# Another assignment of PSUM banks to the products of a fused macaron block, with the order of the work kept

## The edit

The letters, and with them the order of the work, stay. A digit behind a letter now gives the first bank of each product other than gate, up, down and weighted values, whose banks stay as they were: scores and maxima take the couple that begins there in every stretch, and so do transposes, q/k and v; the others take one bank. In attention, scores and maxima share the couples 0-1, 2-3 and 6-7, bank 5 takes the single ones, and bank 4 stays with the weighted values. A couple of maxima is always read by one instruction and released once. What each product waits for is now worked out from the last use of its banks, and only those semaphores are waited for. The core of the diff, with one of the plans cut:

```diff
-        EARLY, EDGE = 5, P // 2
+        EDGE = P // 2
...
-            pair_bank.append(0 if k < EARLY else 2 * ((k - EARLY + 1) % 2))
...
+        COUPLED = ("scores", "max", "transpose", "qk", "v")
...
         PLAN = (
...
-            "semsspmsspppsmsemsspmssmessmpsmppsmsessmpmsspmssppmessmessmpmsspmpp",
...
+            ("s6e5m7s0s2pm5s0s2ppps0m2s6e5m0s2s6pm0s2s6m0e5s2s6m0ps2m6pps0m6s2e5s0s6m2pm0s6s2pm6s2s0ppm6e5"
+             "s0s2m6e5s0s2m6pm0s2s6pm2pp"),
...
-                    if kind in SLOTTED and stretch == "ffn":
-                        at, turn = ((4, 5), (6, 7))[turn], 1 - turn
+                    if kind in COUPLED:
+                        at = (first_bank, first_bank + 1)
                     elif kind in SLOTTED:
-                        at = tuple(5 + (ring + a) % 3 for a in range(2 if kind == "max" else 1))
-                        ring += len(at)
+                        at = (first_bank,)
+                    elif kind in ("gate", "up"):
+                        at = (u % 2 + 2 * (kind == "up"),)
+                    elif kind == "down":
+                        at = (u[0] % DOWN_BANKS,)
+                    elif kind == "pv":
+                        at = (PV_BANK,)
...
+        emptied = {m: ("residual", 2 + m) for m in range(TPC)}
         for kind, n, u, at in order:
             before.append(dict(seen))
+            if kind in ("gate", "up", "down", "scores", "pv") or kind in SLOTTED:
+                counts = {}
+                for b in at:
+                    if b in emptied:
+                        by, count = emptied[b]
+                        counts[by] = max(counts.get(by, 0), count)
+                free_at.append(counts)
...
-                    if in_two(kind, at):
-                        for a in range(2):
-                            dve.tensor_reduce(m_part[:, r, part, col + 8 * a:col + 8 * a + 1], bank(at[a], width),
-                                              AX.X, ALU.max).then_inc(s_slot_read, 1)
-                    else:
-                        dve.tensor_reduce(m_part[:, r, part, col:col + 9:8], both[:, :, 0:width],
-                                          AX.X, ALU.max).then_inc(s_slot_read, 1)
+                    dve.tensor_reduce(m_part[:, r, part, col:col + 9:8], both[:, :, 0:width],
+                                      AX.X, ALU.max).then_inc(s_slot_read, 1)
...
-                if same_bank[b] >= 0:
-                    pe.wait_ge(s_p, same_bank[b] + 1)
-                pe.wait_ge(s_resid, 1 + (had["downs"] if pair_bank[b] else (had["downs"] - 1) // TPC * TPC + 2))
-                dst = [bank(pair_bank[b] + a, CT - q0) for a in range(2)]
+                dst = [bank(b, CT - q0) for b in at]
...
+            def banks_free(counts):
+
+                if "slot" in counts:
+                    pe.wait_ge(s_slot_read, counts["slot"])
+                if "probs" in counts:
+                    pe.wait_ge(s_p, counts["probs"])
...
```

More of the change, by code:

```diff
@@ L176, in macaron_block @@
         W_BANKS = 3
+        PV_BANK, DOWN_BANKS = 4, 4
         GROUP_AT = (0, 1, 1, 1, 3, 3, 6, 6, 12, 12, 12, 14, 16, 16, 18, 20, 22, 26, 26, 27, 28, 29, 29, 31, 31, 31)
@@ L198, in macaron_block @@
         NGRP = NG * NCH
-        EARLY, EDGE = 5, P // 2
+        EDGE = P // 2
         first_pairs = [2 * first_step[NG * c] for c in range(NCH)]
-        pair_bank = []
-        for b in range(2 * len(steps)):
-            k = b - max(f for f in first_pairs if f <= b)
-            pair_bank.append(0 if k < EARLY else 2 * ((k - EARLY + 1) % 2))
-        same_bank = [max([k for k in range(b) if pair_bank[k] == pair_bank[b]], default=-1) for b in range(2 * len(steps))]
         causal = []
@@ L226, in macaron_block @@
         PLAN = (
-            "nffffftfffqqfvffffffffnffffffffmmfmmfffmmffmmmftffffmfmmfmmfmmffmmfmfffmfmmfmmf",
-            ("nmmffffmmmftffmqqvfffnffmmfmmfmmffmmmfffmfmmffmmfmmffmmfmmffmmfmfmmffmmtffmfmmffmmfmmffmmfmf"
-             "mmsfsmmffmmsffmsmf"),
-            "semsspmsspppsmsemsspmssmessmpsmppsmsessmpmsspmssppmessmessmpmsspmpp",
[L231 to L244, removed]
+            ("nffffft4fffq4q6fv4ffffffffnffffffffm4m6fm4m6fffm4m6ffm4m6mft4ffffm5fm2m6fm2m4fm2m4ffm4m6fmff"
+             "fm5fm0m4fm0m4f"),
@@ new lines, in macaron_block @@
+            ("nm6m4ffffm4m6mft4ffm5q6q4v6fffnffm4m6fm4m6fm4m6ffm4m6mfffm5fm4m6ffm4m6fm4m6ffm4m6fm4m6ffm4m6"
+             "fm4fm6m4ffm6mt4ffm7fm2m4ffm2m4fm2m4ffm6m4fm0fm4m6s0fs4m0m6ffm0m4s6ffm0s4mf"),
+            ("s6e5m7s0s2pm5s0s2ppps0m2s6e5m0s2s6pm0s2s6m0e5s2s6m0ps2m6pps0m6s2e5s0s6m2pm0s6s2pm6s2s0ppm6e5"
+             "s0s2m6e5s0s2m6pm0s2s6pm2pp"),
+            ("nfc5c4fffc5fmc4ffm5m6m4fm6fm4m6fc5fm6m4fc7c5fc4fc5fc5c4fc5t6fm4fm6q4q6fnv4m6ffm4m6ffm4m6ffm4"
+             "m6mft4ffm7fffm2m4fm6fm2fm4m6fm0m4fm6fm0s4m6fs0m4m6fm0fm4m6s0fs4m0m6f"),
@@ new lines, in macaron_block @@
+            ("s0m6ps2m0pm6s2s0pm6s2s0m6pm2s0s6pms0s2m5m6s0ps2s0m6s2pps0m6e5s0s2m6pm0s6m2s0m2s6pm0s2s6pm0s2"
+             "s6m2ps0s6m2ps0m6s2s0m2ps6m0pps2s6m0e5s2s0m6pm2s6s0m2ps6m0s2ps6m0ps2s6m0e5s2s6m0pps2s6m0pps2"
+             "s6m0me5pm7s0s2m5e7s0m5ps2m0s6e5s2m0s6pm2m0s6s2m0pm6s2s0pm2s0s6pm0pp"),
+            ("fm4m6ffnc5ffc5c4fc5m6fc5fc5m6fm4fc7c5fm6m4fc7c5fc4m6fm4m6ffm4m6fm4fc7t4fm6mfq4q6nv4fm7ffm4m6"
+             "ffm4m6ft4ffffm2m4fm6m2fm4fm2m6ffm4m6s0fm4m0fm6fs0m4m6fs0m4fm6m0s4fm6fm0s4m6m"),
@@ new lines, in macaron_block @@
+            ("s2s0ps2s6m5m0ps2s0m6ps2m6pm0s2s6pm0s2ps6m0s2pm6s0m2s6m2s0pm6s0s2ps0m2s6s0s6m2ps0m6s2pps0m6s2"
+             "pm0s6s2m0ps6m0s2ps6m0pm2s6s0pm2s6s0m2pm6s0s2pm6s0pm2s6s0e5m2s6s0ps6m0s2s6ps2m0pps6m2s0e5s6m2"
+             "s0ps6m2s0ps6m2s0pm6s2s0pps2s6mm5e5s0m2ps6s0m2ps6m2ps0s6m2ps0m6s2e5s0s2m6ps0m2s6pm2ps0m6s2ps0"
+             "m6s2e5s0m6s2ps0pm2s6s0pm2s6e5m0s2s6pm2s0pm6s2s0m6pm2s0s6pm2s0ps6m0s2s6m2s6ppp"),
+            ("fm4m6fffm4m6ffm4m6ffc5c4fc5fc5c4fm6fc5fc5c4ffm4m6ffm4m6ffc5c4fmc5c4nffm5ffm4m6ffm4t6fffm2m4f"
+             "fffm2m4ffm4m6s0fm4m0s6ffm0m4s6ffm0s6m4ff"),
@@ new lines, in macaron_block @@
+            ("s0m6ps2s0m6e5s2m6s0ps2m6ps0s2m6pm0s6ps2m0s6ps2m0s6m2s0ps6m2s0ps6m2s0pm6s2ps0m6s2ps0m6ps2m0s6"
+             "ps2m0s6s2s6s2m0ms6ps2pps0m5m6s2ps0m6s2ps0m6s2ps0m6s2ps0m6ps2m0s6ps2m0m6s0m6s2ps0m6s2pm0s6pm2"
+             "s0s6pm2s0s6m2ps0s6m2ps0m2s6m2s0ps6m0s2ps6s2m0s6ppm2s0s6ps0m2s6pm0s2s6e5s0m2s6ps0m2ps6m0s2ps6"
+             "m0s2m6s0ps2m6s0ps2m6s0m2s6ps0m2s6ps0m2s6ps0s2pmm5s6s0ps2s6ps0s2ps0pps2s6e5s0s2ps6ps0s2ps6s0p"
+             "s2ps6s0e5s2ps0s6e5s2s0ps6ps2s0e5s6s2ps0ps6s2ps0ps2s6ps0s2ppp"),
@@ L245, in macaron_block @@
+            "fc5fffc5c4ffc5ffffc5fffc5fc5c4fffc5c4fc5c4nfffffffft4ffffffffffffffff",
             "ffffffffffffffffffffffffffffffffffffffffffffffff",
@@ L277, in the_order @@
             for (stretch, k), plan in zip(MAIN, PLAN):
-                turn, ring = 0, 0
                 if stretch == "ffn":
@@ L283, in the_order @@
                         order.append(("resume", k, None, None))
-                for letter in plan:
+                for i, letter in enumerate(plan):
+                    if letter.isdigit():
+                        continue
                     kind, n, u = next(queues[letter])
+                    first_bank = int(plan[i + 1]) if plan[i + 1:i + 2].isdigit() else None
                     at = None
-                    if kind in SLOTTED and stretch == "ffn":
-                        at, turn = ((4, 5), (6, 7))[turn], 1 - turn
+                    if kind in COUPLED:
+                        at = (first_bank, first_bank + 1)
                     elif kind in SLOTTED:
-                        at = tuple(5 + (ring + a) % 3 for a in range(2 if kind == "max" else 1))
-                        ring += len(at)
+                        at = (first_bank,)
[5 more added lines that the diff above has]
+                        at = (PV_BANK,)
                     order.append((kind, n, u, at))
@@ L299, in macaron_block @@
         written = {(kind, n): k + 1 for k, (kind, n, _, _) in enumerate(slots) if kind != "max"}
[L302 to L312, removed]
+        place = written
         def products_of(n, u):
@@ L319, in macaron_block @@
                      for n in HOSTED}
-        before, seen = [], {"pairs": 0, "groups": 0, "downs": TPC, "slots": 0, "low": 0, "projected": 0}
+        before, seen = [], {"pairs": 0, "groups": 0, "downs": TPC, "slots": 0, "projected": 0}
+        free_at = []
+        emptied = {m: ("residual", 2 + m) for m in range(TPC)}
         for kind, n, u, at in order:
             before.append(dict(seen))
+            if kind in ("gate", "up", "down", "scores", "pv") or kind in SLOTTED:
[5 more added lines that the diff above has]
+                free_at.append(counts)
+            else:
+                free_at.append(None)
             if kind == "scores":
                 seen["pairs"] += 1
+                emptied[at[0]] = emptied[at[1]] = ("probs", seen["pairs"])
+            elif kind == "gate":
```

(111 more changed lines are left out.)

## What the kernel has to compute

```python
def attn(x):      # qkv, causal softmax, output projection
    qkv = einsum('bsd,od->bso', x, w_project)          # split into q, k, v, 16 heads of 16
    att = einsum('bhqd,bhkd->bhqk', q, k) / sqrt(16)
    att = softmax(where(causal, -1e9, att))
    out = einsum('bhqk,bhkd->bhqd', att, v)
    return einsum('bsd,od->bso', out, w_out)

def ffn(x):       # MLP width 2048
    gate, up = x @ Wg.T, x @ Wu.T
    return (gelu(gate) * up) @ Wd.T

x = x + 0.5 * ffn(layernorm(x))
x = x + attn(layernorm(x))
x = x + 0.5 * ffn(layernorm(x))
```

## Baseline

| | before |
|---|---|
| median of three runs | 927.32 us |
| span of the profiled execution | 925.8 us |
| TensorE (PE) busy | 904.9 us, 98% |
| VectorE (DVE) busy | 634.0 us, 68% |
| ScalarE (ACT) busy | 473.2 us, 51% |
| GpSimd (POOL) busy | 297.3 us, 32% |
| maxima read from two banks at once (L979) | 211 instructions, 210.4 us |
| maxima read from one bank (L976) | 218 instructions, 128.4 us |
| exponentials (L655) | 320 instructions, 267.2 us |

### Profiler output for the unedited kernel

How to read it: one execution, slowest core, us unless ns; L and a number is a source line. 1 busy time by engine, 2 the same in 40 slices (tenths; PEclk the granted TensorE clock), 3 DMA queues, 4 the chain that set the end, 5 groups by cost and what they waited for, 6 DMA issues and landing times.

```text
span 925.8 us, 16132 instructions
## 1 busy us (share of the span) xinstructions
PE 904.9 (98%) x6259; PEld 400.1 (43%) x6259; DVE 634.0 (68%) x1044; ACT 473.2 (51%) x640; POOL 297.3 (32%) x510
## 2 busy tenths in 40 slices
PE   7999999999999999999999999999999999999998
PEld 5556445544544454323445322234532222345445
DVE  7995346768879877888977887788777771352221
ACT  3562342133257332787332598873359999741340
POOL 4767362233136430132513011143301101433240
PEclk9999999999999999999999999999999999999999
DMA  8000060051000050000015000000000000000000
GB/s 281 1 1 1 1 114 1 1 100 17 1 2 1 1 107 9 1 1 2 1 46 69 25 1 2 2 1 1 1 24 2 1 1 2 1 1 1 24 1 23
DMA packets 19819, 20.24 MB, mean 22 GB/s; under 512 B 3104, under 2 KB 18464, under 8 KB 19744
## 3 DMA queue, kind: packets, MB, share of 16 engines
q1 hardware_dynamic: 18096, 17.77, 8.7%
q10 hardware_dynamic: 1648, 1.44, 0.5%
HBM read 12.78 MB, written 6.29 MB: 21 GB/s over the span
## 4 chain that ended last, share of the span: by engine, by line
PE 90%; DVE 5%; ACT 2%; issue 2%; POOL 1%; DMA 0%; ACTq 0%; DVEq 0%; POOLq 0%
PE ps L1253 13%; PE ps L1044 13%; PE ps L1073 12%; PE ps L1046 12%; PE ps L1045 12%; PE ps L1206 8%; PE ps L1234 7%; PE ps L1074 6%; ACT inter L655 2%; PE ps L1031 1%; PE ps L1177 1%; DVE sg L976 1%; DVE sg L979 1%; PE ps L1218 1%; PE ps L1157 1%
## 5 line engine op out<-in xcount | busy, mean ns | idle before, releaser
L655 ACT ACTIVATE inter<-ps 128x1024 f32<-128x1024 f32 (+3 forms) x320 | 267.2, 896 | 122.0 <-PE ps L1234 120.3
L979 DVE TENSOR_REDUCE sg<-ps 128x2 f32<-128x1024 f32 (+3 forms) x211 | 210.4, 1029 | 35.0 <-PE ps L1206 20.4
L529 POOL TENSOR_TENSOR inter<-wreg,inter 128x512 f16<-128x512 f32 x112 | 130.1, 1168 | 210.8 <-ACT inter L634 210.6
L671 ACT ACTIVATE wreg<-ps,gelu_in 128x512 f32<-128x512 f32 x100 | 68.7, 687 | 226.6 <-PE ps L1046 226.6
L539 POOL TENSOR_SCALAR_AFFINE_SELECT inter<-inter 128x128 f32<-128x128 f32 x256 | 67.6, 295 | 329.7 <-ACT inter L655 329.5
L1073 PE MATMUL ps<-wd,inter 128*128 128x512 f16 x512 | 169.9, 380 | 0.0
L976 DVE TENSOR_REDUCE sg<-ps 128x1 f32<-128x512 f32 (+3 forms) x218 | 128.4, 634 | 33.9 <-PE ps L1206 22.7
L1253 PE MATMUL ps<-inter,v 128*17 128x512 f32 (+3 forms) x1280 | 145.2, 533 | 0.2 <-DVE sg L979 0.2
L1074 PE MATMUL ps<-wd,inter 128*128 128x256 f16 x512 | 139.6, 273 | 0.0
L842 DVE SCALAR_TENSOR_TENSOR wreg<-ps,kappa,wreg 128x512 f32<-128x512 f32 x116 | 86.5, 746 | 71.0 <-PE ps L1046 67.7
L1234 PE MATMUL ps<-qreg,kreg 50*128 50x512 f16 (+3 forms) x640 | 104.1, 350 | 5.0 <-ACT inter L655 2.8
(11 more groups left out here) (137 smaller groups left out, 893.2 us busy)
## 6 DMA issues: line engine op xcount, KB each, us to landing
qk_split<-oT SPq DMA_DIRECT2D x4, 1024.0 KB, 4.1
kreg<-qk_split SPq DMA_DIRECT2D x24, 128.0 KB, 4.4
qreg<-qk_split SPq DMA_DIRECT2D x24, 128.0 KB, 7.2
xres<-in_L_attn_x SPq DMA_DIRECT2D x3, 512.0 KB, 8.8
out_x<-xres SPq DMA_DIRECT2D x3, 512.0 KB, 3.0
kreg<-in_L_ffn_gate_W_packed SPq DMA_DIRECT2D x4, 256.0 KB, 5.8
kreg<-in_L_ffn_up_W_packed ACTq DMA_DIRECT2D x4, 256.0 KB, 7.2
kreg<-in_L_ffn_down_W_packed SPq DMA_DIRECT2D x1, 1024.0 KB, 9.9
```

What stands on the lines that cost most here:

```text
L529: pool.tensor_tensor(inter[:, 1, u, :], prod_ring[:, u % 3, :], inter[:, 0, u, :], ALU.subtract).then_inc(s_inter, 1)
L655: act.activation(p_slot(pair)[:, :, 0:w // EDGE, :], ps[:, 512 * b:512 * b + 1024].rearrange("p (a k q) -> p a k q", a=2, q=EDGE)[:, :, 0: ...
L979: dve.tensor_reduce(m_part[:, r, part, col:col + 9:8], both[:, :, 0:width], AX.X, ALU.max).then_inc(s_slot_read, 1)
```

## Forecast, written ahead of the run

TensorE, busy 904.9 of 925.8 us, was taken as the bound. About 3 us in the last attention, 1.5 in the third and 1 in the two shorter ones made 5.5 off 927.3: 921.8 us, range 916.0 to 927.5.

## On the chip

New time over old: 1.0062, so slower.

The changed kernel takes 933.23 us (median of four runs, 932.73 to 933.55); the kernel before, run beside it, 927.38 us. The ratio is 1.0062, with a 95% interval of 1.0048 to 1.0076: slower by 5.85 us.

What follows compares the result with a forecast made beforehand.

Steps and rivals of the forecast that it cites:

- The same products in the same order: Whole kernel: TensorE's work is unchanged, so time moves only through waits for free banks in attention; nothing counted in feed-forward.
- In three attention stretches TensorE stands idle 2.16, 2.11 and 1.62 us: Attention: TensorE's visible idle time in three stretches, 5.9 us together, with more hidden in small bubbles.
- Scores gain a third couple: Attention: scores alternate over up to three couples of banks instead of two, taking whichever was emptied first; 5.5 us saved.
- A full couple of maxima costs VectorE 148 ns less: VectorE's maxima reads: one read of 1220 ns replaces twice 684 ns; 13 us less VectorE work over 88 full couples.
- VectorE releases the maxima's banks, and is at 82% in 495 to 565 us: VectorE in 495 to 565 us: not the bound, but 82% busy, and its reads free the banks of the maxima.
- The strongest way to the other side: Attention: six shared banks, not seven, and late reads delay scores; 5 us more, 932.5 us; chance of slower 0.15.

## Review

### Why the prediction was wrong

The prediction was 921.8 us, 5.5 us faster (range 916.0 to 927.5); the changed kernel takes 933.2 us, 5.9 us slower than 927.4.

The main cause: before, a unit of maxima in attention mostly lay in two of three banks and VectorE gave each bank back after its own read, so that TensorE wrote the next unit while the second bank was still being read. In the trace of the kernel before 70 units start in this way, 21.1 us ahead of the end of the second read when added up. The change reads both banks at once and gives them back together. With only that early release taken away, the kernel before went from 927.6 to 951.1 us, 23.5 us slower. The change does not lose all of it, because scores and maxima now share three couples: with that sharing undone (maxima on one couple, scores on the two others) the changed kernel took 949.6 instead of 933.2 us, so sharing gives back 16.4 us. Between the two lie 1.5 us, from 951.1 to 949.6 us, for one read instead of two together with leaving bank 5 to the single products. 23.5 - 1.5 - 16.4 = 5.6 us. The three steps lead from the one kernel to the other, so they add up by construction; taken in another order they could divide the loss differently, as the worth of the early release where the couples are shared was not measured.

Point by point:

- "The same products in the same order, so time moves only through waits for banks, and only in attention": right, but for 0.2 us ahead of the second feed-forward. Matched product by product, the seven feed-forward stretches behind the first differ by 0.03 us together and the four attention stretches by +0.50, +2.31, +3.21 and -0.23 us. Computing the waits in the new way, with the old banks, gave 927.4 us, no change.
- "In three attention stretches TensorE stands idle 2.16, 2.11 and 1.62 us": a misreading. The first figure is of 495 to 565 us, which begins inside a feed-forward stretch, and the two others are both of the last attention. By stretch TensorE was visibly idle 2.51, 2.45 and 3.74 us in the second to fourth attention. This did not turn the forecast.
- "Scores gain a third couple, which gives back 3 of the 6.7 us that ScalarE idles in the last attention, and 5.5 us in all": this is the step that failed. A third couple was counted for the scores, and the sum put at nothing what the maxima gave up, their early release: 23.5 us by itself. In the last attention the scores' starts did move closer to the product ahead of each, by 1.3 us in all, but those of the maxima moved away by 1.2 us, and the stretch ended 0.23 us shorter. In the third stretch both moved away, scores by 1.0 us and maxima by 2.2 us.
- "A full couple of maxima costs VectorE 148 ns less, 13 us over 88 couples": mis-sized. Twice the mean of 684 ns counts a part of both instructions double, for they overlap: in the timeline the two reads of a full couple take 1.29 us and the one read 1.23 us. VectorE's busy time fell by 5.2 us over the kernel. The one read is worth something, though: with two reads again, and one release, the changed kernel took 936.5 us, 3.2 us more.
- "VectorE releases the maxima's banks, and is at 82% in 495 to 565 us": the first 26 us of that window belong to a feed-forward stretch; the third attention begins at 521.4 us. There VectorE was busy 69.8 of 90.1 us. It was not short of capacity: TensorE waited for the moment of a release, and at one place in the second attention of the changed kernel it waited 0.42 us for VectorE and VectorE then 0.55 us for TensorE.
- "The strongest way to the other side: a couple is held until one read of 1220 ns ends, six banks where there were seven, 932.5 us": this is the outcome in time, and partly in mechanism. It was priced at a guessed 0.05 us for each of 109 couples and put the scores behind VectorE. In the changed kernel 22 scores start right behind a read of maxima, and 36 maxima do. The gross price of the late release, 23.5 us, was far above 5 us, so that 932.5 us comes near 933.2 by luck: most of that price is cancelled by the 16.4 us of the sharing. A chance of 0.15 for slower was too small: the early release was in the code before, how often it could be used, 90 of 158 times, could be counted from it, and the 21.1 us could be read from its trace.

The Trainium skill, in "Perfetto Trace Analysis", section "Optimizing Scalar/DVE Operations", advises: "If Scalar/Vector aren't saturated, but are causing bubbles on other engines, breaking up instructions may allow work to be completed sooner." VectorE was not saturated (69.8 of 90.1 us in the third attention), so by that rule the two reads should have stayed. The runs bear it out only for two reads that each carry their own release: that release alone is the difference between 927.6 and 951.1 us, while two reads that share one release took 936.5 us against 933.2 us with a single read.

Open: whether sharing together with the full early release would beat 927.4 us. One version with sharing, in which 44 maxima units were again read and released bank by bank, took 935.3 us; but only 18 of its units could use an early release, only 5 did, by 0.7 us in all, and one early product was badly placed in it.

### What to carry to other kernels

Where two engines pass work through few buffers, count when each buffer comes free, not how many there are or how long the reader works: joining two reads that each release a buffer into one with a single release can cost far more than the instruction saves. Look in the order for products that take over a buffer from the one directly ahead, for these run on the early release, and in the trace add up how far ahead of the full release they start: here 21.1 us, against 23.5 us lost when the release was taken away. When a change both takes away such a release and adds freedom elsewhere, price the two apart, each gross: here 23.5 us against 16.4 us, of which only little more than the difference is seen.

### What the runs showed of the hardware

The durations of two VectorE reads in a row overlap in the profile: 684 ns each on average, but 1.29 us for the two, against 1.23 us for one read of both banks, so the mean of one group is no price for the pair. A matmul that waits for a VectorE read starts 0.05 us after the end that the profile gives to it (380.73 to 380.78 us in the trace of the kernel before with both banks given back after the second read, and 381.59 to 381.64 us in that of the changed kernel), and VectorE starts on new maxima 0.43 us after the first matmul of an unmasked unit starts (380.78 to 381.21 us in the first of these traces). So a single buffer handed back and forth costs about half a microsecond a turn on top of the read, an estimate from these two figures.
